# Turning attention probabilities inside a later tile's projection, and adding masks with fewer rows of the array

## The chip, the cores and the metric

The kernel runs on the eight cores of one Trainium2 chip, as one launch. Each core has a matrix engine (TensorE, PE in the profile), VectorE (DVE), ScalarE (ACT), GpSimd (POOL) and a sync engine that issues DMAs (SP). The metric is device time of the slowest core in microseconds; smaller is better. The cores share nothing in this program: every core computes the first layer's two attentions for all rows, in an order rotated by its own rows, and from the second layer on only its own 256 rows.

## The reference

Two decoder layers with layer norm after each block, on `x` of 32 sequences of 64 positions and 512 features. The change touches the first two blocks:

```python
# block 1: self attention, 32 heads of 16, 8 key/value heads, rotary, causal
scores = einsum('bqhd,bkhd->bhqk', rope(x @ Wq), rope(x @ Wk)) / sqrt(16)
scores = where(causal, scores, -inf)
x = layernorm(x + einsum('bhqk,bkhd->bqhd', softmax(scores), x @ Wv) @ Wo)
# block 2: cross attention along the 512 features; 8 heads of 8,
# every position t attends to a window of 16 keys around it
dots = einsum('bhdt,bhdtw->bhtw', q, k_win) * 8 ** -0.5
x = layernorm(x + Wo @ einsum('bhtw,bhdtw->bhdt', softmax(dots), v_win) + bo)
```

After them come a quantised FFN, a latent attention, a second cross attention and a 4-bit FFN.

## The kernel before

The function `attentions0` holds both attentions, as one program per engine with semaphores between them. A tile is 128 rows, which is two sequences of 64; there are NT = 16 tiles, worked one after another in a software pipeline written out by hand.

**First attention.** The loop `for t in TURNS` runs t from -2 to 16, and in turn t each engine works on several tiles at different stages. TensorE's order in one turn is: `project(t+2)` (24 fp16 matmuls, L811: first the 512 query columns, then the 256 key and value columns); in every second turn a piece of the FFN's weights (`blocks.turn`, L355); `attend(t-1)` (L870); `turn_x(t+3)` (L801); `scores(t+1)` (L840 and L846); `turn_q` and `turn_k` (L819, L827); `output(t-1)` (L880); `turn_probs(t)` (L859). The scores, the transposed probabilities and the transposed weight piece all live in the same four PSUM banks, `ps_s`. So `scores(t+1)` waits until tile t's scores are read (`centred`) and tile t-1's turned probabilities are copied out (`pT_ready`), and `turn_probs(t)` waits for `probs_ready` of tile t and `centred` of tile t+1.

The causal mask is added by TensorE: before the score matmuls of a tile, four matmuls (one for each PSUM bank j) multiply a 128x128 bf16 identity, `ident16`, with the mask `causal16` repeated eight times (512 columns), with start=True; the score matmuls, on parts of 32 rows by 64 columns of the array, accumulate on top. Row p of the mask is that of position p modulo 64.

VectorE's order in a turn: `rotate(t+2)` (L1249, L1251), the low halves of two splits (L57), `softmax_a(t+1)` (row maximum L1258, subtraction L1262, which signals `centred`), steps of the weight piece (L306 to L334), `residual` and `moments`, `softmax_b(t+1)` (L1267, L1271). In the turn t == 3 it also calls `prepare_cross()`. ScalarE: `keep_probs(t-1)` (L1096, copies the turned probabilities to SBUF), the normalised rows, the weight piece's copy (L367), `hold_values`, splits (L52), `keep_queries` (L1056), `exps(t+1)` (L1090). GpSimd: `rotated(t+2)` (L1406, L1408), `normalised(t)` (L1417) and parts of the weight piece.

**Cross attention.** The loop over `cross.TURNS` has the same form. A tile's scores come in two groups g of two row blocks r; each group is two mask matmuls (L916: `ident16` times `band16` repeated, 512 columns, 128 rows) and 64 small fp32 products (128 recorded matmuls, L922). Row p of the band mask is that of position p modulo 16. The attended values are again small matmuls (L952). Softmax: L1283, L1287 on VectorE, L1136 on ScalarE.

## Time and profile before

| what | value |
|---|---|
| time, median of 3 runs | 1308.96 us (1307.13 to 1310.77) |
| the profiled execution's own time | 1318.67 us |
| its span, slowest core (0) | 1316.7 us |
| spans of the cores | 1292.6 to 1316.7 us |
| mean granted clock, core 0 and core 6 | 0.859 and 0.892 |
| TensorE busy, share of the span | 1086.2 us, 82% |
| VectorE busy | 987.0 us, 75% |
| ScalarE busy | 658.4 us, 50% |
| GpSimd busy | 385.2 us, 29% |

The time of a run is taken outside; the span is from the first to the last instruction of the slowest core. The granted clock is the share of full speed that TensorE was given. Busy shares are averages over stages with different limits. The first attention's regular turns lie between about 60 and 300 us of core 0, the cross attention's between 304 and 630 us.

### The profile page before, as it was taken

The numbers are of one execution on the slowest core, as the hardware profiler recorded it, in microseconds if no ns is written. First come the engines' busy times: TensorE is split into PE (matmuls) and PEld (weight loads), VectorE is DVE, ScalarE is ACT, GpSimd is POOL, SyncE is SP. The second block draws the span as 40 slices with busy tenths as digits, with TensorE's granted clock in tenths as the row PEclk, the third lists the DMA queues.
The fourth block names the chain that finished last, engine by engine and source line by source line (L and its number), as shares of the span: only waits on it lengthen the run. The fifth ranks groups of instructions, "written<-read, shape, count | busy, mean of one in ns | idle before, by whom it ended". The sixth has DMA issues, their size and how long they took to land. (4 is left out here: it accounts for less than half of the span.)

```text
span 1316.7 us, 34332 instructions; the slowest of 8 cores (1292.6 to 1316.7 us)
## 1 busy us (share of the span) xinstructions
PE 1086.2 (82%) x14970; PEld 685.1 (52%) x14970; DVE 987.0 (75%) x1462; ACT 658.4 (50%) x962; POOL 385.2 (29%) x301
## 2 busy tenths in 40 slices
PE   2799999978999999988399999996636998956477
PEld 1466666645666666665244444443333765624464
DVE  2788888875688777776667549998983598879764
ACT  2355555564565555554122239997952455423121
POOL 0355555551333232433100012222650011114410
PEclk9798888998989787888599999997857999977689
DMA  6111111131121111100201012243427557412100
GB/s 148 30 51 45 42 49 49 37 80 57 47 71 60 62 46 58 52 20 19 81 25 41 1 48 101 96 138 123 160 72 206 152 171 232 153 42 52 53 10 17
DMA packets 55425, 98.50 MB, mean 75 GB/s; under 512 B 14476, under 2 KB 17644, under 8 KB 53900
## 3 DMA queue, kind: packets, MB, share of 16 engines
q1 hardware_dynamic: 55276, 96.31, 23.7%
q8 instruction: 118, 1.93, 0.6%
q14 instruction: 31, 0.25, 0.1%
HBM read 75.58 MB, written 20.71 MB: 73 GB/s over the span
## 5 line engine op out<-in xcount | busy, mean ns | idle before, releaser
L1803 PE MATMUL f0g_ps_w<-f0x_xqT,f0u_wgu 128*128 128x512 f16 (+1 forms) x1056 | 232.6, 381 | 5.3 <-ACT f0g_up L1865 4.0
L1803 PEld LDWEIGHTS f0g_ps_w<-f0x_xqT,f0u_wgu 128*128 128x128 f16 (+1 forms) x1056 | 105.6, 101 | 127.6 <-ACT f0g_up L1865 5.9
L1424 POOL TENSOR_TENSOR a_pr<-a_pr,a_cross_rs 128x1024 f32<-128x1024 f32 x32 | 60.5, 1912 | 156.6 <-DVE a_cross_rs L1297 156.6
L2082 POOL TENSOR_SCALAR f_inner<-f0g_gate_count,f0g_gate_par 128x512 f32<-128x512 uint16 (+1 forms) x44 | 33.9, 771 | 213.5 <-ACT f0g_gate_count L1855 213.5
L1136 ACT ACTIVATE a_pr<-a_sc 128x1024 f32<-128x1024 f32 x32 | 33.9, 1059 | 111.0 <-DVE a_sc L1287 110.9
L922 PEld LDWEIGHTS a_ps_s<-a_kp,a_full 32*64 32x64 f32 x4096 | 74.7, 150 | 27.7 <-issue 27.7
L922 PE MATMUL a_ps_s<-a_kp,a_full 32*64 32x32 f32 x4096 | 79.7, 233 | 10.9 <-issue 10.8
L811 PE MATMUL a_ps_qkv<-a_w_all,f0w_wd 128*128 128x512 f16 (+1 forms) x384 | 75.1, 359 | 14.7 <-DVE f0w_wd L57 14.7
L1283 DVE TENSOR_REDUCE a_cross_mx<-a_ps_s 128x32 f32<-128x1024 f32 x32 | 39.1, 1222 | 53.1 <-PE a_ps_s L922 53.1
L1844 ACT ACTIVATE f_inner<-f0g_ps_w 128x512 f32<-128x512 f32 (+1 forms) x44 | 26.3, 598 | 90.5 <-PE f0g_ps_w L1803 90.5
L811 PEld LDWEIGHTS a_ps_qkv<-a_w_all,f0w_wd 128*128 128x128 f16 x384 | 40.4, 106 | 46.7 <-issue 20.0
L1968 DVE TENSOR_REDUCE f0g_gate_ends<-f_inner 128x1 f32<-128x512 f32 (+1 forms) x44 | 30.1, 684 | 45.6 <-ACT f_inner L1844 45.5
L1306 DVE SCALAR_TENSOR_TENSOR a_w_all<-a_ps_r,a_head_mask,a_w_all 128x256 f32<-128x256 f32 x96 | 46.4, 483 | 17.9 <-ACT a_w_all L1152 15.3
L1417 POOL TENSOR_TENSOR a_pr<-a_pr,a_rs 128x2048 f32<-128x2048 f32 x16 | 58.0, 3623 | 3.8 <-DVE a_rs L1271 3.8
L880 PE MATMUL a_ps_r<-a_w_all,f0w_wd 128*128 128x512 f16 x192 | 50.0, 416 | 6.7 <-ACT f0w_wd L1056 6.7
L157 POOL TENSOR_TENSOR a_rstd<-a_ve,keep_m_half 128x1 f32<-128x1 f32 x32 | 17.6, 550 | 115.1 <-DVE a_ve L141 115.1
L1090 ACT ACTIVATE a_pr<-a_sc 128x2048 f32<-128x2048 f32 x16 | 30.7, 1916 | 38.2 <-DVE a_sc L1262 38.2
L2521 PE MATMUL m_ps_w<-m_xT,m_wq 128*128 128x256 f16 x384 | 46.5, 280 | 0.0
L2572 PE MATMUL m_ps_yo<-h_out_weights,m_aT 128*128 128x512 f16 x192 | 44.1, 387 | 2.9 <-DVE m_aT L57 2.9
L1109 ACT ACTIVATE a_full<-a_ps_qkv,a_q_bias,a_head_mask 128x512 f32<-128x512 f32 x64 | 44.5, 774 | 3.5 <-PE a_ps_qkv L887 3.0
L1258 DVE TENSOR_REDUCE a_mx<-a_ps_s 128x32 f32<-128x2048 f32 x16 | 36.7, 2291 | 12.3 <-PE a_ps_s L846 12.2
L1406 POOL TENSOR_TENSOR f0w_wd<-f0w_wd 128x512 f32<-128x512 f32 x16 | 20.3, 1269 | 79.4 <-DVE f0w_wd L1251 79.4
(337 smaller groups left out, 2726.8 us busy)
## 6 DMA issues: line engine op xcount, KB each, us to landing
up_scratch<-f0g_up SPq DMA_DIRECT2D x40, 256.0 KB, 2.5
f0x_xqT<-up_scratch SPq DMA_DIRECT2D x10, 1024.0 KB, 4.8
x_after<-a_xn SPq DMA_DIRECT2D x32, 256.0 KB, 2.2
h_stage<-in_latent_q SPq DMA_DIRECT2D x8, 1024.0 KB, 7.8
h_stage<-in_latent_o SPq DMA_DIRECT2D x8, 1024.0 KB, 8.7
a_xt<-in_x SPq DMA_DIRECT2D x16, 256.0 KB, 3.3
a_xt<-x_after SPq DMA_DIRECT2D x16, 256.0 KB, 2.8
f0u_xg<-x_after SPq DMA_DIRECT2D x16, 256.0 KB, 2.6
```

Of the source, the lines that this page charges most:

```text
L811: mm = pe.matmul(ps_qkv[:, lo:hi], xT[:, m, c, :], w_all[:, n, c, lo:hi], start=(c, m, n) == products[0], stop=(c, m, n) == products[-1])
L880: mm = pe.matmul(bank("y", turn).rearrange("p c n -> p (c n)"), oT[:, m, c, :], w_all[:, n, c, NW:], start=(c, m, n) == products[0], stop= ...
L922: mm = pe.matmul(cross.ps_s[64 * u:64 * u + 64, r, n, :], cross.q[part, turn % 2, 2 * n + u, :, :].rearrange("p h a -> p (h a)"), cross.kp ...
L1109: ins = nc.scalar.activation(cross.q[:, turn % 2, :, h, :], cross.bank("q", turn).rearrange("p (n a) -> p n a", a=cross.W), ACT.Identity, ...
L1258: nc.vector.tensor_reduce(mx[:, :], scores, AX.X, ALU.max).then_inc(mx_ready, 1)
L1283: nc.vector.tensor_reduce(cross.per_row(cross.mx, g), cross.pair(cross.ps_s, g), AX.X, ALU.max).then_inc(cross.mx_ready, 1)
L1306: nc.vector.scalar_tensor_tensor(cross.own(phase), cross.found(h), cross.head_mask[:, h:h + 1], cross.own(phase), ALU.mult, ALU.add).then_ ...
L1417: nc.gpsimd.tensor_tensor(part, part, rs[:, :].unsqueeze(2).broadcast_to([P, NH, S]), ALU.mult).then_inc(probs_ready, 1)
L1424: nc.gpsimd.tensor_tensor(part, part, cross.per_row(cross.rs, g).unsqueeze(2).broadcast_to([P, 2 * cross.SLOTS, cross.SPAN]), ALU.mult).th ...
L1803: mm = pe.matmul(ps_w[0:r, bank, :], wgu[:, a, m, c, it * P:it * P + r], xqT[:, g, b, c, :], start=(c, a, b) == products[0], stop=(c, a, b ...
L2521: mm = pe.matmul(b[:, r * STEP:(r + 1) * STEP], pieces.wq[:, g % 2, m, c, h * HD1:(h + 1) * HD1], xT[:, n, c, :], start=(c, m, n) == produ ...
L2572: mm = pe.matmul(ps_y[:, t, :], aT[:, m, r, 2 * t:2 * t + 2, :].rearrange("p b q -> p (b q)"), pieces.wo[:, g % 2, n, r, :], start=g == 0 ...
```

## The change

It has two parts.

**Order.** `project(turn)` now multiplies the key and value columns first, then turns the probabilities of tile turn - 3, then multiplies the query columns. So in turn t of the loop the probabilities of tile t-1 are turned in the middle of `project(t+2)`, where before those of tile t were turned at the end of turn t. In the turns that have no projection left (t = 15 and 16) the probabilities of tile t-1 are turned at the start of the turn, and the last tile's at the end as before. ScalarE's, VectorE's and GpSimd's orders stay.

**Masks.** `ident16` is replaced by two placing matrices. `place64` has a one at (p, b*64 + n) where p modulo 64 is n: 64 of its rows put the mask's 64 distinct rows into both halves of the 128 output rows. The four causal mask matmuls use rows 0 to 63 for banks 0 and 1 and rows 64 to 127 for banks 2 and 3, issued in the order 0, 2, 1, 3. `place16` does the same with 16 distinct rows, eight times; the band mask of row-block r uses 16 rows starting at 32r. Building them adds a small reduction, a copy and a wait in `prepare_cross`, and turns a copy into a sum in the start-up.

```diff
@@ -502,6 +502,8 @@
         self.norm, self.blocks = norm, blocks
         self.band = s.sb("band", [P, SPAN])
         self.band16 = s.sb("band16", [P, SPAN], BF16)
+        self.place16 = s.sb("place16", [P, P], BF16)
+        self.at_place = s.sb("at_place", [P, W])
         self.head_mask = s.sb("head_mask", [P, QH])
         self.q_bias = s.sb("q_bias", [P, QH])
         self.wts = s.sb("wts", [P, 4, P])
@@ -527,6 +529,7 @@
         self.ps_w = ps_w
 
         self.consts = s.sem("cross_consts")
+        self.folded = s.sem("folded")
         self.tables = s.sem("cross_tables")
         self.padded = s.sem("padded")
         self.ct_in = [s.sem(f"ct_in{n}") for n in range(self.CR)]
@@ -613,7 +616,7 @@
         sin = s.sb("sin", [P, HD])
         causal = s.sb("causal", [P, S])
         half_mask = s.sb("half_mask", [P, 2])
-        ident16 = s.sb("ident16", [P, P], BF16)
+        place64 = s.sb("place64", [P, P], BF16)
         causal16 = s.sb("causal16", [P, S], BF16)
         full = s.sb("full", [P, DC, NW + D])
         w_all = s.sb("w_all", [P, 2, DC, NW + D], F16)
@@ -806,11 +809,16 @@
                     if turn > 1:
                         pe.wait_ge(v_held, turn - 1)
                         pe.wait_ge(rot_ready, turn - 1)
-                    for lo, hi in ((0, D), (D, NW)):
-                        for c, m, n in products:
-                            mm = pe.matmul(ps_qkv[:, lo:hi], xT[:, m, c, :], w_all[:, n, c, lo:hi],
-                                           start=(c, m, n) == products[0], stop=(c, m, n) == products[-1])
-                    mm.then_inc(qkv_ready, 1)
+                    project_columns(D, NW)
+                    if real(turn - 3):
+                        turn_probs(turn - 3)
+                    project_columns(0, D).then_inc(qkv_ready, 1)
+
+                def project_columns(lo, hi):
+                    for c, m, n in products:
+                        mm = pe.matmul(ps_qkv[:, lo:hi], xT[:, m, c, :], w_all[:, n, c, lo:hi],
+                                       start=(c, m, n) == products[0], stop=(c, m, n) == products[-1])
+                    return mm
 
                 def turn_q(turn):
                     pe.wait_ge(qk_ready, turn)
@@ -836,9 +844,10 @@
                     if turn > 2:
                         pe.wait_ge(pT_ready, turn - 2)
 
-                    for j in range(4):
-                        pe.matmul(ps_s[:, j, :, :, :].rearrange("p a e k -> p (a e) k"), ident16[:, :],
-                                  causal16[:, :].unsqueeze(1).broadcast_to([P, 2 * DC, S]), start=True, stop=False)
+                    for j in (0, 2, 1, 3):
+                        part = slice(S * (j // 2), S * (j // 2) + S)
+                        pe.matmul(ps_s[:, j, :, :, :].rearrange("p a e k -> p (a e) k"), place64[part, :],
+                                  causal16[part, :].unsqueeze(1).broadcast_to([S, 2 * DC, S]), start=True, stop=False)
                     for a in range(DC):
                         for b in range(2):
                             for j in range(4):
@@ -913,7 +922,8 @@
                     if turn > 2:
                         pe.wait_ge(cross.pT_ready, 2 * (turn - 3) + g + 1)
                     for r in (2 * g, 2 * g + 1):
-                        pe.matmul(cross.ps_s[:, r, :, :], ident16[:, :], cross.band16[:, :].unsqueeze(1).broadcast_to([P, cross.SLOTS, cross.SPAN]),
+                        part = slice(32 * r, 32 * r + cross.W)
+                        pe.matmul(cross.ps_s[:, r, :, :], cross.place16[part, :], cross.band16[part, :].unsqueeze(1).broadcast_to([cross.W, cross.SLOTS, cross.SPAN]),
                                   start=True, stop=False)
                     for n in range(cross.SLOTS):
                         for u in range(2):
@@ -968,6 +978,8 @@
                 for t in TURNS[:-1]:
                     if real(t + 2):
                         project(t + 2)
+                    elif real(t - 1):
+                        turn_probs(t - 1)
                     if split_piece(t) is not None:
 
                         if real(t):
@@ -998,7 +1010,7 @@
                         project_k(t - NT + 2)
                     if real(t - 1):
                         output(t - 1)
-                    if real(t):
+                    if t == NT:
                         turn_probs(t)
 
 
@@ -1322,6 +1334,10 @@
 
                     dve.wait_ge(cross.consts, cross.N_CONST)
                     nc.vector.tensor_copy(cross.band16[:, :], cross.band[:, :])
+                    nc.vector.tensor_reduce(cross.at_place[:, :], ident[:, :].rearrange("p (m a) -> p a m", a=cross.W), AX.X, ALU.add).then_inc(cross.folded, 1)
+                    dve.wait_ge(cross.folded, 1)
+                    nc.vector.tensor_copy(cross.place16[:, :].rearrange("p (m a) -> p m a", a=cross.W),
+                                          cross.at_place[:, :].unsqueeze(1).broadcast_to([P, P // cross.W, cross.W]))
                     nc.vector.tensor_scalar(cross.q_bias[:, :], cross.head_mask[:, :], cross.bias[:, 0:1], None, ALU.mult).then_inc(cross.tables, 1)
                     nc.vector.memset(cross.kp[:, :, :], 0.0)
                     nc.vector.memset(xq.ends[:, :, :], 0.0)
@@ -1329,7 +1345,8 @@
 
                 nc.vector.memset(vpair[:, :, :, :, :], 0.0).then_inc(zeroed, 1)
                 dve.wait_ge(consts, N_CONST)
-                nc.vector.tensor_copy(ident16[:, :], ident[:, :])
+                nc.vector.tensor_tensor(place64[:, :].rearrange("p (b n) -> p b n", b=2), ident[:, 0:S].unsqueeze(1).broadcast_to([P, 2, S]),
+                                        ident[:, S:P].unsqueeze(1).broadcast_to([P, 2, S]), ALU.add)
                 nc.vector.tensor_copy(causal16[:, :], causal[:, :])
                 nc.vector.tensor_scalar(cos[:, :], cos[:, :], SPLIT ** -2, None, ALU.mult)
                 nc.vector.tensor_scalar(sin[:, :], sin[:, :], SPLIT ** -2, None, ALU.mult).then_inc(tables, 1)

```

## Rows read from the trace of the kernel before

**Rows 1.** the page's heading, slowest core
```profile
span 1316.7 us, 34332 instructions; the slowest of 8 cores (1292.6 to 1316.7 us)
```

**Rows 2.** stages of core 0: busy by engine, then granted clock, DMA share, GB/s
```profile
62.78:304.16 241.38, 223.61 (x2851) 143.48 (x2851) 194.54 (x234) 141.55 (x210) 123.21 (x99) 0.86 0.18 54
304.16:600.99 296.83, 269.15 (x8134) 189.49 (x8134) 227.75 (x302) 163.55 (x240) 95.33 (x72) 0.86 0.15 48
```

**Rows 3.** core 0's TensorE in time: start, us, operation, [idle before <- releaser]
```profile
86.94 1.23 PE L840 MATMUL a_ps_s<-a_causal,a_ident 128*128 128x512 bf16 x4
...
113.57 4.90 PE L811 MATMUL a_ps_qkv<-a_w_all,f0w_wd 128*128 128x512 f16 x24
...
120.21 1.22 PE L840 MATMUL a_ps_s<-a_causal,a_ident 128*128 128x512 bf16 x4
121.37 1.36 PE L846 MATMUL a_ps_s<-f0w_wd 32*64 32x128 f32 x64
...
127.55 2.30 PE L859 MATMUL a_ps_s<-keep_ident,a_pr 128*128 128x128 f32 x16
...
237.17 1.23 PE L840 MATMUL a_ps_s<-a_causal,a_ident 128*128 128x512 bf16 x4
```

**Rows 4.** one stretch of cores 0, 4 and 6, in that order (columns likewise)
```profile
120.00:140.00 20.00, 19.43 (x275) 12.54 (x274) 15.71 (x20) 11.69 (x21) 14.14 (x12) 0.81 0.21 68
...
120.00:140.00 20.00, 18.93 (x274) 12.51 (x259) 16.53 (x18) 11.20 (x20) 14.35 (x11) 0.81 0.21 68
...
120.00:140.00 20.00, 17.40 (x257) 11.31 (x248) 17.82 (x20) 11.50 (x21) 14.81 (x11) 1.00 0.23 68
```

**Rows 5.** timeline of core 0's VectorE, first attention
```profile
118.50 0.82 DVE L1249 TENSOR_TENSOR f0w_wd<-a_ps_qkv,a_cos 128x640 f32<-128x640 f32 x1 [1.03 <-PE a_ps_qkv L811]
...
122.79 2.29 DVE L1258 TENSOR_REDUCE a_mx<-a_ps_s 128x32 f32<-128x2048 f32 x1 [0.54 <-PE a_ps_s L846]
...
134.61 0.83 DVE L1249 TENSOR_TENSOR f0w_wd<-a_ps_qkv,a_cos 128x640 f32<-128x640 f32 x1 [0.19 <-PE a_ps_qkv L811]
```

**Rows 6.** timeline of core 6's TensorE, first attention
```profile
134.63 1.04 PE L840 MATMUL a_ps_s<-a_causal,a_ident 128*128 128x512 bf16 x4 [0.81 <-ACT a_whole L367]
...
141.60 1.94 PE L859 MATMUL a_ps_s<-keep_ident,a_pr 128*128 128x128 f32 x16 [0.69 <-DVE a_sc L1262]
...
165.12 1.04 PE L840 MATMUL a_ps_s<-a_causal,a_ident 128*128 128x512 bf16 x4 [0.80 <-ACT a_whole L367]
```

**Rows 7.** timeline of core 6's VectorE, first attention
```profile
151.16 2.29 DVE L1258 TENSOR_REDUCE a_mx<-a_ps_s 128x32 f32<-128x2048 f32 x1
```

**Rows 8.** TensorE's waits, core 0, cross attention: us in total, times, longest
```profile
PE a_ps_s L922 <- issue: 10.8, 10, 1.8
PE a_ps_r L952 <- issue: 9.4, 11, 1.2
```

**Rows 9.** timeline of core 0's TensorE, cross attention
```profile
490.32 0.59 PE L916 MATMUL a_ps_s<-a_band,a_ident 128*128 128x512 bf16 x2
490.84 2.07 PE L922 MATMUL a_ps_s<-a_kp,a_full 32*64 32x32 f32 x128
...
506.55 0.86 PE L922 MATMUL a_ps_s<-a_kp,a_full 32*64 32x32 f32 x22 [0.98 <-issue]
...
510.91 1.06 PE L916 MATMUL a_ps_s<-a_band,a_ident 128*128 128x512 bf16 x2
```

**Rows 10.** timeline of core 0's TensorE, second and third tile
```profile
54.06 1.91 PE L840 MATMUL a_ps_s<-a_causal,a_ident 128*128 128x512 bf16 x4
...
62.78 3.45 PE L859 MATMUL a_ps_s<-keep_ident,a_pr 128*128 128x128 f32 x16 [3.49 <-DVE a_sc L1262]
```

**Rows 11.** timeline of core 0's ScalarE, first attention
```profile
129.88 1.87 ACT L1096 COPY a_pT<-a_ps_s 128x2048 f32<-128x2048 f32 x1 [0.53 <-PE a_ps_s L859]
```

**Rows 12.** timeline of core 0's VectorE, preparation of the cross attention
```profile
102.92 0.77 DVE L1249 TENSOR_TENSOR f0w_wd<-a_ps_qkv,a_cos 128x640 f32<-128x640 f32 x1
```

**Rows 13.** group of instructions, core 0: count, busy us, mean ns
```profile
L916 PE MATMUL a_ps_s<-a_band,a_ident 128*128 128x512 bf16 x64 | 21.5, 421 | 2.0 <-issue 2.0
```

## The prediction

> **What bounds the kernel now.** I read the page's heading first [rows 1]: the time is that of the slowest core. Then I asked for the two stages that the change touches, as two windows of core 0 [rows 2]: the first attention's sixteen tiles (241 us, TensorE busy 224) and the cross attention's (297 us, TensorE busy 269). TensorE is the fullest engine in both, VectorE next (195 and 228). Both have a mean granted clock of 0.86, but for different reasons, and that matters for what a saved microsecond of TensorE is worth.
>
> In the first attention a turn handles one tile, and every second turn also turns a piece of FFN weights. On core 0 nine turns, from mask group to mask group, take 237.17 - 86.94 = 150.2 us [rows 3], 16.7 each, with the clock at 0.81 and TensorE busy 19.4 of 20 us [rows 4]. VectorE, which must do the rotation and the softmax of each tile, has gaps there: it waits 1.03 and 0.19 us for the projection, and 0.54 us for the scores [rows 5]. So TensorE sets the pace on core 0. On core 6 the same work runs at clock 1.00 with TensorE busy only 17.4 of 20 [rows 4], and two turns take 165.12 - 134.63 = 30.49 us [rows 6], 15.25 each. There VectorE starts the maximum at 151.16 with no gap [rows 7]: at full clock VectorE is the bound. The reader should keep this: the slow cores are TensorE-bound, the fast ones are not, and the time is a slow core's.
>
> In the cross attention TensorE has few waits for engines. Its largest are for "issue", 10.8 and 9.4 us inside the small matmuls [rows 8]: nothing in the profile holds it back, as if its own instructions came late. The clock falls to half for stretches: a pair of masks that takes 0.59 us at 490.3 takes 1.06 at 510.9 [rows 9].
>
> **The masks of the first attention.** Before: four matmuls of 512 columns with 128 rows. At clock 0.81 they take 121.37 - 120.21 = 1.16 us up to the first score matmul [rows 3]. After: the same four, each on 64 rows, in the order 0, 2, 1, 3, so that neighbours use different halves of the array. No row shows a 64-row matmul. The bounds: if neighbours do not overlap, nothing is saved; if they overlap fully, two of four matmuls disappear. One matmul is worth: two masks to the next start take 490.84 - 490.32 = 0.52 us at full clock [rows 9], four take 1.16 x 0.81 = 0.94, so a matmul is (0.94 - 0.52) / 2 = 0.21 us and 0.10 us are left for the change from 128 rows to 32. The nearest row for overlap is the score group itself: 64 recorded matmuls (32 products) on 32 x 64 parts of the array, of 128 columns each, in 1.36 us [rows 3]; one full-array mask matmul streams 512 columns in 0.26 us at this clock, so the 32 score products' 4096 columns would need 2.1 us one after another even in a single pass. Disjoint parts do overlap. I take full overlap: 2 x 0.26 = 0.52 us at clock 0.81. From it goes one more change of shape, since the transposes before the masks use 128 rows, the masks 64 and the scores 32, where before only one change stood: 0.10 / 0.81 = 0.12 us. So 0.40 to 0.52, taken 0.46 us a turn.
>
> The Trainium skill ("TensorEngine Tiling (Array Packing)", Key Properties) says that changing the tiling mode, and not just the tile, drains TensorE. By that rule the extra change costs a pipeline's tail; the trace has one such change, from masks to scores, and prices it at 0.10 us, which is what the sum above already takes; if it were a whole tail (a last mask lasts 0.59 - 0.21 = 0.38 us, 0.17 beyond its streaming, [rows 9]) the turn would save 0.07 us less, 0.7 us in all.
>
> Does the saving land? VectorE's gap ahead of the maximum is 0.54 us in the tighter turn [rows 5], more than 0.46. So on a 0.81 core it lands in full: 10 turns (the mask rows of about 1.22 us, 86.94 to 237.17, ten of them, the first, one of the middle and the last in [rows 3]) x 0.46 = 4.6 us. At full clock VectorE binds (no gap, [rows 7]): nothing in the plain turns, and in the turns with a weight piece the mask is behind ScalarE's copy (0.80 us wait, [rows 6]) and then VectorE catches up, which I put at 0.3 us. Core 0 has about four such turns at full clock at both ends: 0.5 us, plus 0.35 for the last tile, whose softmax is awaited: 0.8 us together. Tile 2's masks ran at half clock, 1.91 us [rows 10], and the chain scores, maximum, subtraction, turning was awaited there: 2 x 0.43 - 0.1 = 0.75 us.
>
> **The turned probabilities, moved.** Before, tile t's probabilities are turned at the end of turn t, once tile t+1's scores have been read out. After, they are turned in turn t+1 between the key/value columns and the query columns of the projection. The same matmuls, no DMA, no new semaphore. What it removes is the wait at the turning: 3.49 us at its first use [rows 10], 0.69 us per turn at full clock (141.60 in [rows 6]), and none at 0.81 (127.55 in [rows 3] has no bracket). What is queued behind it on TensorE is now only the query part, two thirds of a 4.9 us projection, 3.3 us; in that time ScalarE must copy the turned probabilities (1.87 us, [rows 11]) before the attended values may start. 3.3 (2.7 at full clock) covers 1.87 on both kinds of core. If the cover were gone altogether, the copy would be awaited whole, 1.9 us in each of 13 turns. The first 3.49 us wait now has the key/value columns ahead of it: a third of the projection's 4.9 x 0.81 = 4.0 us at full clock [rows 3], 1.3 us gained. At 0.81 the rest gains nothing, as there is no wait; at full clock the gap is removed but VectorE binds: nothing. The last two tiles have no projection to hide in and run as before. Sum: 1.3 us.
>
> **Small VectorE edits.** In the start-up one 128x128 copy becomes one sum of the same size, ahead of VectorE's wait for the weights: nothing, and a tenth of a microsecond if that cover were gone. In the preparation of the cross attention, a reduction, a wait and a copy are added; the nearest row is a reduction of 2048 columns in 2.29 us [rows 5], so 0.15 for 128 columns, and as much for the copy; with two starts and a wait 0.3 to 0.7, taken 0.5. VectorE is late there already (rotation at 102.92 with no gap, [rows 12]), but the next turn has 1.03 us of gap [rows 5], so about 0.2 us survive. First attention in all: 4.6 + 0.8 + 0.75 + 1.3 - 0.2 = 7.3 us (rounded).
>
> **The masks of the cross attention.** Two matmuls per group of scores, on 128 rows before, on 16 rows of two different 32-row strips after; 32 groups. Full overlap saves one matmul: 0.21 us at full clock, 0.43 at half. The 64 masks are busy 21.5 us [rows 13]; a pair takes 0.59 at full and 1.06 at half clock [rows 9], so 26 pairs are at full and 6 at half clock: 26 x 0.21 + 6 x 0.43 = 8.0 us. The number of changes of shape stays. Against it: "issue" waits stand in 10 of the 32 score groups [rows 8] (506.55 in [rows 9]); if instructions are what is late there, arriving 0.21 us earlier is waited off again: 10 x 0.21 = 2.1. With all 21 such waits it is 4.4. I take 2.1: 5.9 us.
>
> **Sum.** 7.3 + 5.9 = 13.2 us, off the profiled execution's own 1318.67 us (span 1316.7): 1305.5. That execution is 9.7 us above the median of the runs; the terms are per turn and hold there too: 1308.96 - 13.2 = 1295.8, said as 1296. A measurement of this kernel can tell about 0.3%, 3.9 us: faster is below 1305.0, slower above 1312.9.
>
> **Rivals.**
> (a) More half clock in the cross attention: slower. The clock's mean there is 0.86 [rows 2]; it falls to half after stretches that hold issue waits and small matmuls, as at 506.55 [rows 9]. The masks are the only wide 16-bit matmuls there, and they shrink. If the mean fell to 0.80, the same work (0.86 x 297 = 255) would take 319 us: +22, net 9 slower, 1318. It decides once the mean falls below 0.82 (255 / 310). For it: half clock follows thin stretches. Against: masks are 21 of 269 busy us. Chance 0.12.
> (b) The change does not do what it says: neighbouring masks run one after another. Then the move's 1.3 us are left, less 0.2 for VectorE and 10 x 0.12 for the added change of shape: no gain, 1309, no change. Against it: the score groups overlap [rows 3]; for it: they are 32-row parts, and no row has a 64-row or a 16-row matmul. Chance 0.14.
> (c) More is waited off: 4.4 us in the cross attention for all 21 issue waits, and the first attention's tighter turns lose half of theirs to VectorE's gap of 0.19 ahead of the rotation [rows 5]: 13.2 - 2.3 - 2.3 = 8.6 at most, some 6 with the lower mask value and a dearer change of shape; 1303, faster. Chance 0.17.
> (d) The slow cores leave clock 0.81 in the first attention, where core 6 never enters it. Then nine turns cost 15.25 instead of 16.7 us: 13 us instead of the masks' 4.6, total 13.2 + 8.4 = 21.6, 1287. For it: the same program escapes it on core 6, with TensorE less filled. Against: TensorE stays above 90% on the others. The Trainium skill ("TensorE: Matmul & The Clock Gate", the note on the peak-current limiter) says that 13/16 takes a whole die once three of its cores run dense matmuls; here the trace disagrees, as core 4 is at 0.81 and core 6 of its die at 1.00 [rows 4]. By the rule all eight would stay slowed, (d) would be out and the forecast stands. Chance 0.12.
> The forecast itself (8 to 18 us gained): 0.45, in that case 1291 to 1301.
>
> **Range and chances.** Faster: 0.45 + 0.17 + 0.12 = 0.74, less 0.02 for the weak end of (c): 0.72. Same 0.16, slower 0.12. The range reaches from 1284, the far side of (d) with the issue waits costing nothing, to 1309, which holds (b) and leaves out (a).
>
> **What would show it.** Right: the mask group before the scores near 0.65 us instead of 1.16 at clock 0.81, and 0.3 instead of 0.52 in the cross attention; two turns near 32.3 us on core 0; no wait at the turning of probabilities save the last tiles; the attended values following the query columns without a wait for ScalarE. Wrong: masks' starts still 0.2 us apart; VectorE's gap before the maximum gone with turns no shorter; longer issue waits in the score groups; a mean clock below 0.82 in the cross attention.

## The result and the profile after

The change makes the kernel slower. The changed kernel has a median of 1318.28 us (21 executions, 1307.24 to 1358.44) against 1308.94 for the kernel before in the same session (21 executions), and the ratio is 1.0058 [1.0034, 1.0082], some 7.6 us. Medians here are of all executions; ratios and core means leave out the executions in which a die was disturbed, and the executions profiled in e11, e12 and e15 below are such ones. The forecast was 1296 us; what came is the rival (a), which had a chance of 0.12.

The time of the slowest core moves by several microseconds from one execution to the next, so a second number is used below: the **core mean**, the span averaged over all eight cores and all counted executions. It is 1301.3 us for the changed kernel (18 executions). For the kernel before it is 1296.5 us (30 executions, in the session of e1 below, as the cores' spans of its own session are not known): 4.8 us slower. In four sessions the kernel before has core means from 1296.5 to 1301.8 us, so this 4.8, unlike the ratio, can be off by some microseconds. The clock over the whole span is 0.8735 against 0.8903.

The head of the page after, for [rows 1]. The last line is the granted clock of TensorE in 40 slices of the span, in tenths:

```profile
span 1312.0 us, 34334 instructions; the slowest of 8 cores (1286.3 to 1312.0 us)
PE 1067.0 (81%) x14970; PEld 676.2 (52%) x14970; DVE 987.2 (75%) x1464; ACT 657.4 (50%) x962; POOL 382.6 (29%) x301
PEclk9899999998768878787599999997857998988579
```

This span is shorter than that of [rows 1], 1316.7. Who compares only these two executions reads an improvement. The execution profiled before was an unlucky one: six of its cores ran the first attention at clock 0.81 (three cores are shown in [rows 4]), which another profiled execution of the same kernel did on two cores only (e1 below). The stages have to be compared apart. The first attention and the cross attention of core 6, as windows, for [rows 2] (busy time of PE, PEld, DVE, ACT, POOL, then granted clock, DMA share, GB/s):

```profile
107.17:286.00 178.83, 155.95 (x2253) 103.15 (x2251) 150.41 (x183) 109.97 (x166) 95.71 (x77) 0.96 0.18 56
288.00:630.00 342.00, 305.01 (x8904) 213.67 (x8904) 248.72 (x342) 180.07 (x266) 107.31 (x84) 0.78 0.14 45
```

The first attention runs at 0.96 and is quick. The cross attention runs at 0.78 and lasts 342 us: there the time goes, and not by VectorE, whose 248.72 us of work are those of the kernel before (249.51 in the window of e1 below).

TensorE of core 6 in time, for [rows 6, 9, 10] (start, us, operation, idle before it):

```profile
60.93 1.94 PE L868 MATMUL a_ps_s<-keep_ident,a_pr 128*128 128x128 f32 x16 [2.33 <-DVE a_sc L1274]
...
158.28 1.17 PE L879 MATMUL a_ps_r<-a_pT,f0w_wd 128*32 128x64 f32 x64
...
161.91 0.61 PE L849 MATMUL a_ps_s<-a_causal,a_place 64*128 64x512 bf16 x4 [1.47 <-ACT a_whole L367]
162.45 1.21 PE L855 MATMUL a_ps_s<-f0w_wd 32*64 32x128 f32 x64
...
168.91 1.91 PE L868 MATMUL a_ps_s<-keep_ident,a_pr 128*128 128x128 f32 x16
...
192.02 0.91 PE L849 MATMUL a_ps_s<-a_causal,a_place 64*128 64x512 bf16 x4 [1.07 <-ACT a_whole L367]
192.86 2.01 PE L855 MATMUL a_ps_s<-f0w_wd 32*64 32x128 f32 x64
...
223.22 0.61 PE L849 MATMUL a_ps_s<-a_causal,a_place 64*128 64x512 bf16 x4 [1.87 <-ACT a_whole L367]
...
299.17 0.39 PE L926 MATMUL a_ps_s<-a_band,a_place 16*128 16x512 bf16 x2
299.49 2.07 PE L932 MATMUL a_ps_s<-a_kp,a_full 32*64 32x32 f32 x128
...
364.80 0.61 PE L926 MATMUL a_ps_s<-a_band,a_place 16*128 16x512 bf16 x2
```

The kernel before, core 6, has behind the masks of 134.63 [rows 6]:

```profile
135.59 1.21 PE L846 MATMUL a_ps_s<-f0w_wd 32*64 32x128 f32 x64
```

Four things are to be seen. Up to the first score product the four causal masks take 162.45 - 161.91 = 0.54 us at full clock (135.59 - 134.63 = 0.96 before), the two band masks 299.49 - 299.17 = 0.32 us (0.52 before): neighbours on different rows overlap fully. The turned probabilities have no wait any more (168.91, no bracket) where [rows 6] had 0.69 us, but the masks' wait for ScalarE's weight piece is longer by as much (1.47 against 0.80). Two turns take 192.02 - 161.91 = 30.11 us, against 30.49 in [rows 6]. And half clock comes at places that had none: at 192.86 the scores take 2.01 instead of 1.21 us.

The issue waits of the cross attention, core 6, for [rows 8], and one stretch of core 4 there:

```profile
PE a_ps_s L932 <- issue: 11.1, 11, 1.7
...
PE a_ps_r L962 <- issue: 3.1, 4, 1.4
```

```profile
372.00:389.00 17.00, 15.62 (x295) 9.05 (x289) 8.77 (x14) 6.63 (x9) 4.18 (x4) 0.50 0.10 34
```

The issue waits did not grow. The stretches at half clock did. Read in windows of one microsecond, the eight cores of the profiled execution hold 32 half-clock stretches of 13 us or more in their cross attention, such as this one, when the last one of each core, at the very end of the stage, is left out; the profiled execution of the kernel before in e1 holds 7 by the same count, and most of its stretches are of 7 us.

### The profile page after: what moved, and what is told of

It reads as the page before. It is cut to its first block and busy times, and to the rows that moved or that the text cites. A ratio compares the mean times of both kernels' runs of the same rounds, so it can differ in the third digit from the quotient of the medians.

```text
span 1312.0 us, 34334 instructions; the slowest of 8 cores (1286.3 to 1312.0 us)
## 1 busy us (share of the span) xinstructions
PE 1067.0 (81%) x14970; PEld 676.2 (52%) x14970; DVE 987.2 (75%) x1464; ACT 657.4 (50%) x962; POOL 382.6 (29%) x301
## 5 line engine op out<-in xcount | busy, mean ns | idle before, releaser
L932 PE MATMUL a_ps_s<-a_kp,a_full 32*64 32x32 f32 x4096 | 84.5, 239 | 11.1 <-issue 11.1
L932 PEld LDWEIGHTS a_ps_s<-a_kp,a_full 32*64 32x64 f32 x4096 | 79.2, 158 | 21.5 <-issue 21.4
L819 PE MATMUL a_ps_qkv<-a_w_all,f0w_wd 128*128 128x256 f16 (+1 forms) x384 | 69.9, 335 | 14.3 <-DVE f0w_wd L57 14.3
L889 PE MATMUL a_ps_r<-a_w_all,f0w_wd 128*128 128x512 f16 x192 | 47.2, 398 | 6.4 <-ACT f0w_wd L1068 6.4
L2538 PEld LDWEIGHTS m_ps_w<-m_xT,m_wq 128*128 128x128 f16 x384 | 38.3, 100 | 5.4 <-issue 0.6
```

The lines of the kernel that those rows point to most:

```text
L819: mm = pe.matmul(ps_qkv[:, lo:hi], xT[:, m, c, :], w_all[:, n, c, lo:hi], start=(c, m, n) == products[0], stop=(c, m, n) == products[-1])
L889: mm = pe.matmul(bank("y", turn).rearrange("p c n -> p (c n)"), oT[:, m, c, :], w_all[:, n, c, NW:], start=(c, m, n) == products[0], stop= ...
L932: mm = pe.matmul(cross.ps_s[64 * u:64 * u + 64, r, n, :], cross.q[part, turn % 2, 2 * n + u, :, :].rearrange("p h a -> p (h a)"), cross.kp ...
L2538: mm = pe.matmul(b[:, r * STEP:(r + 1) * STEP], pieces.wq[:, g % 2, m, c, h * HD1:(h + 1) * HD1], xT[:, n, c, :], start=(c, m, n) == produ ...
```

## The experiments

Sixteen runs were made in four sessions (e1 to e4, e5 to e8, e9 to e12, e13 to e16), each session on a chip of its own and each run beside the kernel before on that chip; its core mean in them was 1296.5, 1297.3, 1298.5 and 1301.8 us. "Cross" gives, for the profiled execution, the mean over the eight cores of the time at which the cross attention starts, how long it lasts, and its granted clock there (one execution for each line; e1, e2 and e3, whose cross attention is the same, have 0.877 to 0.883). The counted executions are few for some: three for e9, four for e16, five for e5, e10, e13 and e14. No kernel leaves anything of the result out: a mask that is added twice is written with start=True twice, so that the second overwrites the first.

| kernel | ratio [95%] | core mean, change | cross starts | lasts | clock |
|---|---|---|---|---|---|
| changed kernel | 1.0058 [1.0034, 1.0082] | +4.8 | 287.8 | 333.2 | 0.826 |
| e1 before, control | 0.9998 [0.9967, 1.0029] | +0.5 | 295.4 | 322.6 | 0.883 |
| e2 move alone | 0.9986 [0.9950, 1.0023] | -0.8 | 294.3 | 323.3 | 0.880 |
| e3 causal masks alone | 0.9972 [0.9931, 1.0013] | -3.9 | 287.8 | 324.5 | 0.877 |
| e4 band masks alone | 1.0099 [1.0062, 1.0136] | +10.3 | 292.4 | 332.5 | 0.829 |
| e5 the same, one after another | 1.0081 [1.0025, 1.0137] | +10.9 | 293.0 | 332.8 | 0.841 |
| e6 band masks on 64 rows | 1.0007 [0.9960, 1.0054] | +1.5 | 292.4 | 323.7 | 0.861 |
| e7 before, band masks twice | 0.9962 [0.9919, 1.0005] | -4.8 | 291.8 | 316.7 | 0.936 |
| e8 change without band masks | 0.9965 [0.9918, 1.0012] | -4.5 | 286.7 | 319.6 | 0.887 |
| e9 e8, band masks twice | 0.9887 [0.9805, 0.9969] | -12.1 | 289.9 | 316.0 | 0.940 |
| e10 e9 without the move | 0.9945 [0.9864, 1.0026] | -10.4 | 292.2 | 318.1 | 0.925 |
| e11 e10, three times | 1.0045 [0.9987, 1.0102] | +3.8 | 291.0 | 327.5 | 0.941 |
| e12 change, band masks on 64 rows | 0.9961 [0.9910, 1.0012] | -4.3 | 287.6 | 327.4 | 0.854 |
| e13 change, a wide mask before each narrow | 1.0132 [1.0066, 1.0197] | +15.7 | 289.6 | 342.3 | 0.844 |
| e14 e8, masks of group 0 twice | 0.9868 [0.9819, 0.9917] | -16.2 | 288.4 | 312.2 | 0.927 |
| e15 e8, masks of group 1 twice | 0.9987 [0.9945, 1.0029] | -2.6 | 287.5 | 323.0 | 0.898 |
| e16 e9 again | 0.9891 [0.9839, 0.9944] | -13.1 | 286.8 | 317.8 | 0.935 |

In e1, two cores were at clock 0.81 in the first attention and start the cross attention at about 304 us; the other six start near 292.5. For the first attention e4 (292.4, no core at 0.81) is therefore the better kernel to compare starts with.

### e1 to e4: the kernel before, and each part by itself

The first is the kernel before, unchanged. The second moves the turned probabilities only:

```diff
-                    for lo, hi in ((0, D), (D, NW)):
...
+                    project_columns(D, NW)
+                    if real(turn - 3):
+                        turn_probs(turn - 3)
+                    project_columns(0, D).then_inc(qkv_ready, 1)
```

The third and the fourth have the masks of one attention only:

```diff
-                    for j in range(4):
-                        pe.matmul(ps_s[:, j, ...], ident16[:, :], causal16[:, :]...)
+                    for j in (0, 2, 1, 3):
+                        part = slice(S * (j // 2), S * (j // 2) + S)
+                        pe.matmul(ps_s[:, j, ...], place64[part, :], causal16[part, :]...)
```

```diff
-                        pe.matmul(cross.ps_s[:, r, :, :], ident16[:, :], cross.band16[:, :]...)
+                        part = slice(32 * r, 32 * r + cross.W)
+                        pe.matmul(cross.ps_s[:, r, :, :], cross.place16[part, :], cross.band16[part, :]...)
```

> The kernel before, unchanged: a control that gives spans and granted clocks of all eight cores for many executions. Every theory: ratio 1.000 within 0.3%. Its mean over the cores and executions is what the other runs are held against.

> Only the move of the turned probabilities; both masks on 128 rows as before. Theory A (the loss lies in the cross attention's masks, where fewer active rows bring more half clock): 1 to 3 us faster, ratio 0.998 to 0.999, cross attention as before. Theory B (the move itself costs, by waits in the turns with a weight piece): slower by 3 us or more, first attention longer. Theory C (every cut of TensorE's work only moves its waits): no change within 0.2%.

> Only the causal masks on 64 rows; order and band masks as before. Theory A: 2 to 5 us faster where the first attention is bound by TensorE, ratio 0.996 to 0.999. Theory B: 2 to 5 us faster too. Theory D (half clock also appears in the first attention when its masks shrink): ratio 1.000 or above, with stretches of half clock between 100 and 260 us that the kernel before does not have.

> Only the band masks on 16 rows; order and causal masks as before. Theory A: the cross attention's mean granted clock falls from about 0.86 to 0.82 or less over the cores, it gets 5 to 15 us longer, ratio 1.005 to 1.010. Theories B and C: its clock stays, 6 us faster or no change, ratio 0.995 to 1.000.

The band masks alone cost 10.3 us of core mean, more than the whole change; the other two parts together (e8 below) give 4.5 back, and 10.3 - 4.5 = 5.8 is near the 4.8 of the whole. The cross attention of one core, in a window of e1:

```profile
292.00:617.00 325.00, 282.29 (x8905) 200.68 (x8906) 249.51 (x343) 179.00 (x267) 107.29 (x84) 0.88 0.15 48
```

and of e4:

```profile
293.00:625.00 332.00, 291.49 (x8905) 205.77 (x8906) 249.65 (x343) 178.93 (x267) 107.48 (x84) 0.83 0.15 47
```

In both rows VectorE, ScalarE and GpSimd did the same work. TensorE had less to do, and was busy 9 us longer, at 0.83 instead of 0.88.

A pair of band masks is 0.20 us shorter, but not each group of scores gains that. Where the matmul ahead of the masks uses all 128 rows, the narrow masks add a change of shape. A group behind such a matmul (L887, L890 in e4) at full clock, in e1 (core 5) and in e4 (core 0):

```profile
304.39 1.13 PE L887 MATMUL a_ps_qkv<-a_xt,a_wts 128*128 128x512 f32 x2
305.35 0.59 PE L916 MATMUL a_ps_s<-a_band,a_ident 128*128 128x512 bf16 x2
305.87 2.07 PE L922 MATMUL a_ps_s<-a_kp,a_full 32*64 32x32 f32 x128
```

```profile
308.79 1.12 PE L890 MATMUL a_ps_qkv<-a_xt,a_wts 128*128 128x512 f32 x2
309.85 0.39 PE L920 MATMUL a_ps_s<-a_band,a_place 16*128 16x512 bf16 x2
310.17 2.07 PE L926 MATMUL a_ps_s<-a_kp,a_full 32*64 32x32 f32 x128
```

From the matmul ahead to the first product it is 1.48 us before and 1.38 after: 0.10 us gained, not 0.20. The masks of e4 start later by this 0.10 behind L890 and behind the turned weight pieces (L355, L358), which are 19 of a core's 32 groups.

The causal masks alone bring the start of the cross attention from 292.4 to 287.8 us, 4.6 us, with no core at 0.81. TensorE of core 0 in e3, two mask groups two turns apart:

```profile
132.34 0.61 PE L842 MATMUL a_ps_s<-a_causal,a_place 64*128 64x512 bf16 x4 [0.81 <-ACT a_whole L367]
...
162.43 0.60 PE L842 MATMUL a_ps_s<-a_causal,a_place 64*128 64x512 bf16 x4 [0.80 <-ACT a_whole L367]
```

The same of core 6 in e2, where the masks are wide and the turning is moved:

```profile
132.59 1.04 PE L845 MATMUL a_ps_s<-a_causal,a_ident 128*128 128x512 bf16 x4 [1.87 <-ACT a_whole L367]
...
163.06 1.04 PE L845 MATMUL a_ps_s<-a_causal,a_ident 128*128 128x512 bf16 x4 [1.31 <-ACT a_whole L367]
```

In e3 two turns take 30.09 us instead of 30.49: of the 2 x 0.4 us that the masks give up in two turns at full clock, 0.40 shorten them. In e2 they take 30.47: the move saves nothing, it carries the wait from the turning to the masks.

### e5 and e6: is it the overlap, or the rows?

In e5 both masks of a group use the same rows 0 to 15, so they cannot overlap; in e6 they use 64 rows each, of `place64` in place of `place16`:

```diff
-                        part = slice(32 * r, 32 * r + cross.W)
+                        part = slice(32 * 0, 32 * 0 + cross.W)
```

```diff
-                        part = slice(32 * r, 32 * r + cross.W)
+                        part = slice(S * (r % 2), S * (r % 2) + S)
```

> As e4, but both band masks of a group use the same 16 rows of the array, so they cannot overlap and last as long as before. Theory A1 (the clock follows how many rows of the array work): the clock stays low, near 0.83 in the cross attention, and the 6 us of overlap are gone as well: ratio 1.010 to 1.020. Theory A2 (the clock fell because the masks became shorter, so the stretch of small matmuls became thinner): it comes back to 0.88, ratio 0.998 to 1.003.

> The kernel before, with the band masks on 64 rows of the array, the two of a group on different halves: the same duration as on 16 rows, but all 128 rows work. Theory A1: cross attention's clock near 0.88 and 4 to 8 us less, ratio 0.994 to 0.998. Theory A2: clock as in e4, near 0.83, ratio 1.006 to 1.012.

TensorE's timeline of core 0 in e5, one pair of masks:

```profile
304.91 0.60 PE L920 MATMUL a_ps_s<-a_band,a_place 16*128 16x512 bf16 x2
```

Its window of the cross attention:

```profile
291.00:624.00 333.00, 297.87 (x8905) 206.54 (x8906) 250.08 (x343) 178.61 (x267) 107.33 (x84) 0.83 0.14 47
```

and that of core 7 in e6:

```profile
293.00:616.00 323.00, 284.01 (x8902) 200.46 (x8902) 248.95 (x342) 178.19 (x266) 107.32 (x84) 0.85 0.14 48
```

In e5 a pair of masks takes 0.60 us, as long as the 0.59 of [rows 9], and still the clock falls to 0.84 and the kernel is 10.9 us slower. Over all counted executions the clock of the whole span says the same: 0.8775 in e5, 0.8826 in e6 and 0.8874 for the kernel before beside them. So the loss needs neither the shorter time nor the overlap. Rows alone differ between e4 and e6: pairs of the same duration, the same changes of shape, 16 rows against 64, and +10.3 against +1.5 us. So few rows in the masks are what costs. With 64 rows the clock is 0.861, and the time is that of before. The first theory had expected 0.88 and 4 to 8 us less for e6, and missed: between 128 and 64 rows, the overlap, the added change of shape and the rows differ at once, and which of them keeps the clock below 0.883 was not told apart.

The Trainium skill ("TensorE: Matmul & The Clock Gate", HAM oscillation) puts falls to half clock down to gaps in which the array is idle. The trace of e5 disagrees with that as the reason of this difference: TensorE is idle for 35 us of the window (busy 297.87 of 333) and for 43 us in e1 (282.29 of 325), and yet the clock is lower in e5.

### e7 to e11: more wide masks

If few rows lower the clock, more wide work should raise it. e7 is the kernel before with each band mask multiplied twice; e8 is the changed kernel with the band masks of before; e9 is e8 with them twice, e10 is e9 without the move, and e11 is e10 with them three times. The edit, of which e11 has one more copy:

```diff
                     for r in (2 * g, 2 * g + 1):
+                        pe.matmul(cross.ps_s[:, r, :, :], ident16[:, :], cross.band16[:, :]..., start=True, stop=True)
                         pe.matmul(cross.ps_s[:, r, :, :], ident16[:, :], cross.band16[:, :]..., start=True, stop=False)
```

> The kernel before, with each band mask (128 rows) multiplied twice, the second overwriting the first. It adds 64 matmuls of 512 columns, 0.21 us each at full clock: 14 us if the clock stays (ratio 1.011). Theories A1 and A2 both: more wide work lifts the clock above 0.90 and gives part of it back, ratio 1.000 or below. If the clock has nothing to do with the masks: 1.011 or more.

> The changed kernel with its band masks back on 128 rows: the move and the causal masks on 64 rows together. Theory A: all of the loss is in the band masks, so 3 to 8 us faster than before, ratio 0.994 to 0.998. If the move and the causal masks hinder one another: 1.000 or more.

> The move, the causal masks on 64 rows, and the band masks on 128 rows, each multiplied twice (as e7). If the parts add: e8's 4.5 and e7's 4.8 us of the cores' mean, 9 us faster, ratio 0.991 to 0.995. If the clock gives only once: as e7.

> As e9 without the move. If the move brings stretches of half clock into the first attention that cost what its removed wait gains, this equals e9 within 0.2%: ratio 0.991 to 0.995. If the move gains, e9 is 2 us or more faster than this one.

> As e10 with the band masks multiplied three times: 14 us more of work at full clock. The cross attention's clock was 0.88, then 0.94 with two; if it goes on to 0.97 or more, the stage lasts as long as with two (ratio 0.991 to 0.997); if the clock has nothing left to give, 8 us or more slower than e10.

The window of the cross attention of core 5 in e7:

```profile
292.00:608.00 316.00, 283.66 (x8970) 199.32 (x8968) 249.45 (x343) 177.34 (x266) 107.34 (x84) 0.92 0.15 49
```

and of core 3 in e8:

```profile
286.00:607.00 321.00, 279.46 (x8904) 197.71 (x8902) 249.00 (x342) 178.31 (x266) 107.34 (x84) 0.88 0.15 48
```

64 more wide matmuls, 64 x 0.21 = 13 us of work at full clock, and the stage is 5.9 us shorter than in e1, because the clock rises from 0.883 to 0.936. e9 does the same to e8: 7.6 us of core mean (12.1 - 4.5), compared across two sessions by way of the kernel before. The third copy brings little more clock (0.941, against 0.925 in e10 and 0.940 in e9) and does not pay: the stage is 9.4 us longer than in e10, the core mean 14.2. The move, by e9 against e10, is worth 1.7 us here, less than their intervals can tell.

### e12 and e13: mending the changed kernel

e12 is the changed kernel with the band masks on 64 rows (the edit of e6). e13 keeps the masks on 16 rows and puts a wide one, which is overwritten, ahead of each:

```diff
                         part = slice(32 * r, 32 * r + cross.W)
+                        pe.matmul(cross.ps_s[:, r, :, :], cross.place16[:, :], cross.band16[:, :]..., start=True, stop=True)
                         pe.matmul(cross.ps_s[:, r, :, :], cross.place16[part, :], cross.band16[part, :]..., start=True, stop=False)
```

> The changed kernel with its band masks on 64 rows instead of 16, at the same duration. If the rows at work decide: most of the loss is gone, ratio 0.995 to 1.001, with a clock of 0.86 in the cross attention as in e6. If the move and the narrow masks act together against the clock: above 1.003.

> The changed kernel with a wide matmul (128 rows, 512 columns, its result overwritten) ahead of each of its 64 narrow band masks: 14 us more work at full clock than the changed kernel. If wide work is what the clock lacks: the cross attention's clock rises from 0.83 to 0.88 or more, and the added work costs little: ratio to the kernel before 1.000 to 1.008, no slower than the changed kernel. If the fall had another cause: 1.014 or more.

e12 is 9.1 us of core mean below the changed kernel (+4.8 to -4.3, by way of the kernel before): a second pair in which only 16 rows became 64. e13 was a miss: it has the wide work of e8 and yet a clock of 0.844. TensorE's timeline of core 4 in e13, one group of masks:

```profile
402.82 0.38 PE L926 MATMUL a_ps_s<-a_band,a_place 128*128 128x512 bf16 x1
403.13 0.39 PE L928 MATMUL a_ps_s<-a_band,a_place 16*128 16x512 bf16 x1
403.45 0.39 PE L926 MATMUL a_ps_s<-a_band,a_place 128*128 128x512 bf16 x1
403.77 0.38 PE L928 MATMUL a_ps_s<-a_band,a_place 16*128 16x512 bf16 x1
404.08 2.07 PE L934 MATMUL a_ps_s<-a_kp,a_full 32*64 32x32 f32 x128
```

and the window of its cross attention:

```profile
287.00:626.00 339.00, 314.64 (x8969) 210.12 (x8968) 249.61 (x343) 178.44 (x266) 107.40 (x84) 0.84 0.14 46
```

The starts are 0.31 to 0.32 us apart. Two wide masks of one shape are 0.21 apart, as here on core 0 of e7:

```profile
301.68 0.38 PE L916 MATMUL a_ps_s<-a_band,a_ident 128*128 128x512 bf16 x1
301.89 0.38 PE L918 MATMUL a_ps_s<-a_band,a_ident 128*128 128x512 bf16 x1
```

So each change of shape costs 0.10 us, and e13 has two more of them in each group than the changed kernel. The wide work is there as in e8, the last thing before the small products is a narrow mask, and the clock stays low. So "enough wide work in the stage" is refuted as a sufficient cause. What exactly the clock follows stays open: the narrow masks directly ahead of the small products and the changes between the shapes were not told apart.

### e14 to e16: where the wide mask stands

e14 doubles the masks of group 0 only, e15 those of group 1, both on e8; e16 is e9 once more.

```diff
                     for r in (2 * g, 2 * g + 1):
+                        if g == 0:
+                            pe.matmul(cross.ps_s[:, r, :, :], ident16[:, :], cross.band16[:, :]..., start=True, stop=True)
                         pe.matmul(cross.ps_s[:, r, :, :], ident16[:, :], cross.band16[:, :]..., start=True, stop=False)
```

> As e9, but only the masks of group 0 are doubled, at whose score matmuls the half clock often begins. If wide work is lacking at that place: as e9 or up to 5 us faster. If its amount per turn decides: clock 0.91 and a time between e8 and e9.

> As e14 for group 1, whose masks lie between two stretches of wide work. If the place decides: clock near e8's 0.887 and 2 to 4 us slower than e8. If the amount decides: as e14.

> The kernel of e9 on the same chip as e13 to e15, since few of its runs were undisturbed: ratio 0.989 to 0.994.

The window of the cross attention of core 0 in e14:

```profile
287.00:597.00 310.00, 275.48 (x8935) 195.37 (x8933) 248.98 (x343) 176.78 (x266) 107.34 (x84) 0.92 0.15 50
```

and of core 0 in e15:

```profile
284.00:601.00 317.00, 281.46 (x8938) 199.57 (x8938) 249.38 (x343) 177.90 (x267) 107.36 (x84) 0.90 0.15 49
```

The same added work, 32 wide matmuls, gains 11.7 us over e8 (-4.5 to -16.2) ahead of group 0 and loses 1.9 us (-4.5 to -2.6) ahead of group 1, compared across two sessions; e14 against e15, in one session, is 13.6 us. The clock goes with it: 0.927 in e14, 0.898 in e15, 0.887 in e8. Length times clock is 312.2 x 0.927 = 289 us in e14 and 323.0 x 0.898 = 290 us in e15, so the clock accounts for the 10.8 us between the two stages. What the two runs were expected to show if the place decides is near what came: e14 is 4.1 us faster than e9, e15 1.9 us slower than e8. Why a wide mask ahead of group 0 does more for the clock is open. The profiled executions do not show the gain in their spans: what follows the cross attention, which no edit touches, took 693 us in e14's and 679 us in e15's (means over the cores), so the 13.6 us rest on the core means of five and seven executions. e14 has the lowest ratio of the study, 0.9868 [0.9819, 0.9917]; e9 and e16 lie within its interval. e16 repeats e9: 0.9891 after 0.9887.

## Why the prediction was wrong

**The step that failed** is the term of the cross attention, "26 x 0.21 + 6 x 0.43 = 8.0", less 2.1 for issue waits, 5.9 us gained. Its overlap was right: 0.20 us a pair at full clock. Two things were wrong. The small one is "The number of changes of shape stays": ahead of the masks a change is added in 19 of the 32 groups or more, 0.10 us each (1.48 and 1.38 us in the rows of e1 and e4), 1.9 of the 8.0 us. The one that turned the sign is that the term held the clock at what it was with the wide masks in place, and the clock was not a given. It fell from 0.883 to 0.829 with this edit alone, and 5.9 us gained became 9.9 us lost in the profiled executions (322.6 to 332.5), 10.3 in the core mean. Length times clock did shrink, from 322.6 x 0.883 = 285 to 332.5 x 0.829 = 276 us; it is a rough measure, as waits do not double at half clock. Less work took longer.

**Rival (a)** named the falling clock and its sign to look for, "a mean clock below 0.82 in the cross attention"; the profile after shows 0.826 over the cores and 0.78 on the slowest. Its threshold of 0.82 belonged to the 0.86 of [rows 2]; from the 0.883 of e1 the same working, 285 / (322.6 + 13.2), puts it at 0.85, so a smaller fall decides than the text had in mind. Its chance of 0.12 came from a comparison of busy times, "masks are 21 of 269 busy us". That is the wrong measure: in e5 the masks' busy time is unchanged, and the loss is whole. For the same reason "half clock follows thin stretches" is not what e5 shows, as nothing got thinner in time there. For (a) stood what the text itself says, that the masks are the only wide 16-bit matmuls in a stage which is at half clock part of the time (its regular turns also hold wide fp32 ones, L887). That its 1318 is the measured median is partly luck: it set 22 us lost against 13.2 gained, the profiled executions show 10.6 against 4.6.

**The masks of the first attention**: right in the overlap, not in where it counts. Four masks take 0.54 us instead of 0.96 at full clock, and the added change of shape costs no more than the 0.10 that was counted (e13 prices one at 0.10). The 4.6 us for ten turns at clock 0.81 rested on a condition of one profiled execution; without it, e3 still gains 4.6 us up to the cross attention, since at full clock a pair of turns gives 0.40 us, where the forecast had 0.3 in the turns with a weight piece and nothing in the others, and the rest must lie in the first tiles and the last, which were not taken apart. That the two numbers are both 4.6 is luck.

**The move**: the cover by the query columns holds, the attended values wait for nothing (158.28, no bracket), and the first turning waits 2.39 us on core 0 instead of 3.49 [rows 10], and 2.33 on core 6 instead of 4.09: 1.1 and 1.8 us less, about the 1.3 forecast. At full clock "the gap is removed but VectorE binds: nothing" is what e2 shows (30.47 us for two turns, -0.8 us in all, within its interval). It has a price that no step held: short stretches at half clock within the first attention, such as that at 192.86 above. Between 100 and 260 us of the profiled execution e2 has one or two on seven of its cores, e8 one to four on each, the changed kernel two to four on each, and e1, e3 and e4 have none. A pair of turns on core 6 after that holds none takes 30.11 us; the next, which holds this one, 31.20: 1.1 us more. What in the new order brings them was not tried. The VectorE edits cannot be told from nothing.

**Rival (d)**. In e2, cores 0 and 1 are at 0.81 in the first attention and cores 2 and 3 of the same die are not, as cores 4 and 6 in [rows 4]: the trace again disagrees with the rule of the Trainium skill ("TensorE: Matmul & The Clock Gate", the note on the peak-current limiter) that was cited there. That a core leaves 0.81 is a matter of the execution (six cores in the profiled one of before, two in e1, none in e3 and e4), not shown to be one of the change.

Sum by stages, full clock in the first attention: 4.6 us gained up to the cross attention (292.4 to 287.8), 10.6 lost in it (322.6 to 333.2), together 6 us slower in the profiled executions; the core mean over all says 4.8.

## What to carry to other kernels

Where the granted clock of a stage is below full, a matmul's busy time is not what it costs: read the clock stage by stage over all cores before and after, and put a chance on it by what kind of matmul is removed, not by how much of it. Before making a wide matmul narrow among many small ones, try the opposite, a wide one more, and try each place for it by itself: here 32 of them, 7 us of added work, gave the lowest time in one place and nothing in the other. And take a stage's limit from several executions, as one profiled execution can run a stage at 0.81 that another runs at full clock.

## What was not expected of the hardware

- Masks on 16 instead of 128 rows, of the same duration (0.60 and 0.59 us a pair), went with a mean granted clock of the stage of 0.841 instead of 0.883; the wide masks twice raised it to 0.936. The clock had only its two levels there, 1.2 and 2.4 GHz; the mean is their mix.
- A change between 128 and 16 rows costs 0.10 us each time (0.31 against 0.21 us from start to start), and the Trainium skill ("TensorEngine Tiling (Array Packing)", Key Properties) says that a change of tiling mode drains TensorE, with which this agrees.
- The same wide work added ahead of one group of small products gained 11.7 us over e8, with a clock of 0.927, and ahead of the other lost 1.9 us, with 0.898. Why is open.
